# High halves of the patches made by rounding DMAs instead of ScalarE, in a ViT tower kernel on 8 cores

## What was changed

GpSimd gets a new step `cast`, which issues two DMAs from DRAM to `pat_hi`; they read the fp32 patches a second time and write fp16. It stands in the order of steps near the start of each turn, before the embedding of the group before has been followed by much else, and at three hand-chosen places of the prologue. ScalarE's two copies for each of the groups 1 to 7 are gone. GpSimd's subtraction now waits for SyncE's load and for the rounding DMA, and TensorE for the rounding DMA.

```diff
-    embed0 cb0 embed1 norm1 f0 g1 h0 cb1 g0 f1 xn1 xt3 h1 w0 w1 xt2 f2 comb0 h2 xt0 cb2 f3 comb1 h3 w2 ta comb2 tb cb3
+    embed0 cb0 embed1 norm1 f0 g1 h0 cb1 g0 f1 xn1 xt3 h1 w0 w1 xt2 f2 cast comb0 h2 xt0 cb2 f3 comb1 h3 w2 ta comb2 tb cb3
...
-    if kind == "split":
+    if kind in ("cast", "split"):
         return EARLY
...
-    soft0@0 piece4@0 soft1@0 soft2@0 x0@0 piece5@0 z0@0 piece6@0 split@1 x1@0 x2@0 soft3@0 z1@0 soft4@0 conv0@0 z2@0
+    soft0@0 cast@1 piece4@0 soft1@0 soft2@0 x0@0 piece5@0 z0@0 piece6@0 split@1 x1@0 x2@0 soft3@0 z1@0 soft4@0 conv0@0 z2@0
...
-    conv2@0 piece9@0 ga@0 conv3@0 piece10@0 embed0@1 xt2@0 embed1@1 cb0@0 cb1@0 g0@0 norm1@1 g1@0 xt1@0 cb2@0 xt3@0
+    conv2@0 piece9@0 ga@0 conv3@0 piece10@0 embed0@1 xt2@0 embed1@1 cb0@0 cb1@0 g0@0 norm1@1 g1@0 xt1@0 cb2@0 cast@2 xt3@0
...
-    xt3@1 f0@0 ta@2 h0@0 tb@2 f1@0 h1@0 cb0@1 g1@1 cb1@1 g0@1 w0@1 comb0@0 w1@1 f2@0 dt@2 h2@0 w2@1 cb2@1 soft0@2 f3@0
+    xt3@1 f0@0 ta@2 cast@3 h0@0 tb@2 f1@0 h1@0 cb0@1 g1@1 cb1@1 g0@1 w0@1 comb0@0 w1@1 f2@0 dt@2 h2@0 w2@1 cb2@1 soft0@2 f3@0
...
# GpSimd
             def split_lo(g):
 
                 for n, part in enumerate(half_of if g else ()):
-                    pool.wait_ge(patch_hi.sem, patch_hi.at(g, n + 1))
+                    pool.wait_ge(patch_in[n].sem, patch_in[n].at(g, 16))
+                    pool.wait_ge(patch_cast[n].sem, patch_cast[n].at(g, 16))
                     gp.tensor_tensor(pat_lo[:, part], patches[:, part], pat_hi[:, part], ALU.subtract).then_inc(patch_lo.sem, 1)
...
+            def cast_patches(g):
+
+                pool.wait_ge(full.sem("embed1", g - 1), full.at("embed1", g - 1))
+                for n, part in enumerate(half_of):
+                    gp.dma_start(pat_hi[:, part], D["patches"][g][:, part]).then_inc(patch_cast[n].sem, 16)
...
# ScalarE
-            def split_hi(g):
-
-                if g:
-                    act.wait_ge(full.sem("embed1", g - 1), full.at("embed1", g - 1))
-                for n, part in enumerate(half_of if g else first_of):
-                    if g:
-                        act.wait_ge(patch_in[n].sem, patch_in[n].at(g, 16))
-                    else:
-                        act.wait_ge(first_in[n], 16)
-                    A(pat_hi[:, part], patches[:, part], ACT.Copy).then_inc(patch_hi.sem, 1)
...
+            def first_hi():
+
+                for n, part in enumerate(first_of):
+                    act.wait_ge(first_in[n], 16)
+                    A(pat_hi[:, part], patches[:, part], ACT.Copy).then_inc(patch_hi, 1)
...
# TensorE, embed(g, s)
-                pe.wait_ge(patch_hi.sem, patch_hi.at(g, HALVES))
+                for part in patch_cast:
+                    pe.wait_ge(part.sem, part.at(g, 16))
```

More of the change, by code:

```diff
@@ L106, in stage_of @@
     return FRONT
-OTHER_STEPS = ("s", "cb", "glow", "norm", "soft", "conv", "w", "gate", "split", "store", "base", "xn", "keep")
+OTHER_STEPS = ("cast", "s", "cb", "glow", "norm", "soft", "conv", "w", "gate", "split", "store", "base", "xn", "keep")
 MIX_BANKS = 3
@@ L368, in build @@
         patch_in = [Count(sem(f"patches{n}_loaded"), 16, 0) for n in range(HALVES)]
-        patch_hi = Count(sem("patches_hi"), HALVES, KP)
+        patch_cast = [Count(sem(f"patches{n}_cast"), 16, 0) for n in range(HALVES)]
+        patch_hi = sem("patches_hi")
         patch_lo = Count(sem("patches_lo"), HALVES, KP)
@@ L629, in lo @@
                                      ALU.subtract).then_inc(flo_ready.sem, 1)
-            steps = {"split": split_lo, "norm1": norm1, "base": add_base, "oa": sum_squares, "ss": ss, "norm2": norm2}
+            steps = {"cast": cast_patches, "split": split_lo, "norm1": norm1, "base": add_base, "oa": sum_squares, "ss": ss, "norm2": norm2}
             for n in range(PIECES):
@@ L646, in _ @@
             A = nc.scalar.activation
-            def split_hi(g):
-                if g:
-                    act.wait_ge(full.sem("embed1", g - 1), full.at("embed1", g - 1))
-                for n, part in enumerate(half_of if g else first_of):
-                    if g:
-                        act.wait_ge(patch_in[n].sem, patch_in[n].at(g, 16))
-                    else:
-                        act.wait_ge(first_in[n], 16)
-                    A(pat_hi[:, part], patches[:, part], ACT.Copy).then_inc(patch_hi.sem, 1)
-                if g == 0:
-                    act.wait_ge(rest_in, 16)
-                    A(rest_hi, rest_raw, ACT.Copy).then_inc(rest_split, 1)
+            def first_hi():
+                for n, part in enumerate(first_of):
+                    act.wait_ge(first_in[n], 16)
+                    A(pat_hi[:, part], patches[:, part], ACT.Copy).then_inc(patch_hi, 1)
+                act.wait_ge(rest_in, 16)
+                A(rest_hi, rest_raw, ACT.Copy).then_inc(rest_split, 1)
             def hi_a(g, u, out, ready):
@@ L881, in _ @@
             steps = {"bias": decay_rates, "wproj": w1_high, "xn1": xn1, "xn2": xn2, "ta": ta, "tb": tb, "t2a": t2a, "t2b": t2b, "soft0": soft,
-                     "route": route_exp, "split": split_hi, "gate": lambda g: [gated_high(g, k) for k in range(2)],
+                     "route": route_exp, "gate": lambda g: [gated_high(g, k) for k in range(2)],
                      "cpart": cum_parts, "base": norm_residual, "glow": keep_low,
@@ L899, in _ @@
                 steps[f"s{n}"] = lambda g, n=n: y_high(g, n)
-            split_hi(0)
+            first_hi()
             walk(steps)
@@ L913, in _ @@
             for k, part in enumerate(first_of):
-                dve.wait_ge(patch_hi.sem, patch_hi.at(0, k + 1))
+                dve.wait_ge(patch_hi, k + 1)
                 V.tensor_tensor(pat_lo[:, part], patches[:, part], pat_hi[:, part], ALU.subtract).then_inc(patch_lo.sem, 1)
@@ L1374, in first_embed @@
                 for k in range(KP):
-                    pe.wait_ge(patch_hi.sem, patch_hi.at(0, k + 1))
+                    pe.wait_ge(patch_hi, k + 1)
                     products(hi, tok_hi, k, start=(k == 0))
```

## The computation

```python
# x: 128 images, 3 x 224 x 224
patches = _extract_patches(images)                       # (128, 196, 768)
h = jnp.einsum('bnd,hd->bnh', patches, W) + b + pos      # embedding, 192 wide
h = h + attn(_layernorm(h))       # Mamba2 block: in_proj, causal conv of 4 taps, softplus dt,
                                  # selective scan with 6 heads of 64, gate, RMS norm, out_proj, gate, out_w
h = h + ffn(_layernorm(h))        # shared expert plus the best 2 of 3 routed ones, each
                                  # (silu(x @ gate) * (x @ up)) @ down, 192 -> 384 -> 192
```

## Where the time went without the edit

| | before |
|---|---|
| median of 3 executions, us | 506.85 (506.29 to 569.12) |
| the profiled execution: its time, us | 507.48 |
| its span on the slowest core, us | 505.8 |
| spans of the 8 cores, us | 499.6 to 505.8 |
| TensorE busy, share of span | 462.8 us, 91% |
| VectorE busy | 397.9 us, 79% |
| ScalarE busy | 382.1 us, 76% |
| GpSimd busy | 257.3 us, 51% |
| HBM read, written | 24.25 MB, 2.48 MB |
| DMA queue of SyncE's DMAs, share of 16 engines | 17.7% |

### Its profile

One profiled execution on the slowest core, in us unless ns is written; L12 is line 12 of the kernel. 1 busy time (PEld: TensorE's weight loads), 2 busy tenths in 40 slices (PEclk: granted clock), 3 DMA queues, 4 the chain that ended last, 5 costly groups with the idle time before them and its releaser, 6 DMA issues.

```text
span 505.8 us, 11760 instructions; the slowest of 8 cores (499.6 to 505.8 us)
## 1 busy us (share of the span) xinstructions
PE 462.8 (91%) x4184; PEld 327.6 (65%) x4184; DVE 397.9 (79%) x1000; ACT 382.1 (76%) x836; POOL 257.3 (51%) x266
## 2 busy tenths in 40 slices
PE   3857488799999999999999999999999998998995
PEld 2735355566686777776777668666867674765564
DVE  4647689789988997899779995999699978963652
ACT  3379787688779978999699969996999679635531
POOL 4188474336834467446642754465645523852332
PEclk9867769799999999999999999999999999998999
DMA  7954520110023000500050004200200011000100
GB/s 220 306 132 121 167 80 16 47 53 1 1 95 122 1 2 3 211 5 2 2 204 14 1 1 134 84 1 2 97 25 2 3 53 69 3 1 2 54 1 29
DMA packets 11035, 29.96 MB, mean 59 GB/s; under 512 B 1648, under 2 KB 2736, under 8 KB 10976
## 3 DMA queue, kind: packets, MB, share of 16 engines
q1 hardware_dynamic: 10976, 29.20, 17.7%
HBM read 24.25 MB, written 2.48 MB: 53 GB/s over the span
## 4 chain that ended last, share of the span: by engine, by line
PE 69%; DVE 10%; ACT 7%; issue 5%; DMA 4%; POOL 3%; SPq 1%; POOLq 0%; DVEq 0%; ACTq 0%
PE down L1691 5%; PE down L1693 4%; PE down L1692 4%; PE gate L1664 4%; PE mix L1554 4%; PE mix L1577 3%; PE mix L1427 3%; PE gate L1667 3%; PE gate L1665 3%; PE gate L1666 3%; PE up L1667 3%; PE up L1664 3%; PE up L1666 3%; PE up L1665 3%; PE gate L1672 2%
## 5 line engine op out<-in xcount | busy, mean ns | idle before, releaser
L628 POOL TENSOR_TENSOR fh_lo<-fh,fh_hi 128x384 f16<-128x384 f32 (+1 forms) x96 | 92.8, 968 | 126.9 <-ACT fh_hi L855 126.8
L1691 PE MATMUL down<-down_hi,fh_hi 128*128 128x192 f16 (+1 forms) x300 | 74.0, 247 | 2.2 <-DVE acc L1309 1.0
L1693 PE MATMUL down<-down_hi,fh_lo 128*128 128x192 f16 (+1 forms) x300 | 73.8, 246 | 0.0
L1692 PE MATMUL down<-down_lo,fh_hi 128*128 128x192 f16 (+1 forms) x300 | 73.8, 246 | 0.0
L855 ACT ACTIVATE fh_hi<-fh 128x384 f16<-128x384 f32 (+1 forms) x96 | 50.3, 524 | 11.2 <-DVE fh L1295 10.3
L1102 DVE SCALAR_TENSOR_TENSOR conv<-xpad,cols,conv 128x392 f32<-128x392 f32 x72 | 46.0, 639 | 2.8 <-ACT conv L710 1.1
L821 ACT ACTIVATE decay<-cum_all,ncum 98x196 f32<-98x196 f32 x96 | 43.0, 448 | 3.6 <-DVE wgt L1138 3.6
L848 ACT ACTIVATE ft<-gate 128x384 f32<-128x384 f32 (+1 forms) x56 | 27.6, 492 | 21.2 <-PE gate L1672 13.6
L1309 DVE SCALAR_TENSOR_TENSOR acc<-down,comb,acc 128x192 f32<-128x192 f32 (+1 forms) x75 | 28.6, 411 | 18.5 <-PE down L1693 18.0
L1138 DVE SCALAR_TENSOR_TENSOR wgt<-decay,gm 98x588 f32<-98x588 f32 x48 | 39.0, 835 | 2.6 <-ACT decay L822 2.3
L1295 DVE TENSOR_TENSOR fh<-ft,up 128x384 f32<-128x384 f32 (+1 forms) x56 | 31.1, 556 | 9.9 <-ACT ft L848 7.4
(11 more groups left out here) (303 smaller groups left out, 1563.5 us busy)
## 6 DMA issues: line engine op xcount, KB each, us to landing
patches<-in_patches SPq DMA_DIRECT2D x14, 576.0 KB, 5.4
cum_all<-cum_scratch SPq DMA_DIRECT2D x24, 300.1 KB
out<-acc SPq DMA_DIRECT2D x8, 288.0 KB, 4.2
acc<-h SPq DMA_DIRECT2D x7, 288.0 KB, 2.5
patches<-in_patches SPq DMA_DIRECT2D x6, 192.0 KB, 7.1
cum_all<-in_w SPq DMA_DIRECT2D x2, 547.0 KB, 10.1
ft<-in_experts_gate SPq DMA_DIRECT2D x2, 384.0 KB, 3.6
fh<-in_experts_up SPq DMA_DIRECT2D x2, 384.0 KB, 4.1
```

The source lines that it names most:

```text
L628: gp.tensor_tensor(fh_lo[:, e % 2, k, c], fh[:, (t - 1) % 2, c], fh_hi[:, e % 2, k, c], ALU.subtract).then_inc(flo_ready.sem, 1)
L1691: M(out, hi, down_hi[:, w], start=(k == 0), stop=False, skip_group_check=True)
L1692: M(out, hi, down_lo[:, w], start=False, stop=False, skip_group_check=True)
L1693: ins = M(out, lo, down_hi[:, w], start=False, stop=(k == NF - 1), skip_group_check=True)
```

## Expected

The prediction took TensorE to set the pace in the full turns, so only the prologue could gain. From 506.85 us it took 2 us gained from two copies and 1 us lost to DMAs: 505.9 us, range 503.5 to 510.

## Measured

New time over old: 1.0128, so slower.

The change makes the kernel slower: 513.30 us against 506.61 us (medians), a ratio of 1.0128 with a 95% interval of 1.0103 to 1.0153. ScalarE did get lighter, from 382.1 to 367.5 us busy on the slowest core of each profile, and the end came later all the same. Medians here are over all executions, a few of which ran with the cores of a die at a lower clock (the 569.12 us of the kernel before); ratios and intervals leave those out.

What follows compares the result with a forecast made beforehand.

Steps and rivals of the forecast that it cites:

- That the turns are TensorE's, so that nothing changes there: Full turns: TensorE is busy 52.72 of 53 us and sets the pace, so taking copies off ScalarE buys nothing.
- TensorE has none left to give back: Full turns, 206 to 259 us: ScalarE has slack, TensorE has no slack left, so nothing is gained.
- The 1 us gained from each of the copies for groups 1 and 2: Prologue: removing ScalarE's copies at 38.80 and 65.02 us, which delay awaited work, gains 1 us each, 2 us in all.
- The 1 us lost to the traffic of the rounding DMAs: Prologue: group 1's extra 1.18 MB, about 4 us of DMA work, delays weight loads, and GpSimd must issue: 1 us lost.
- The way to the slower side: Prologue: rounding DMAs cost several microseconds each to issue or move data slower; TensorE waits some 4 us, giving 511 us.
- ScalarE's relief is worthless in the turns: Turns: taking 2.2 us of copies a group off ScalarE buys nothing, as ScalarE has slack there.
- the DMA engines have room there: Turns: DMA engines are 19% busy, and the added DMAs have tens of microseconds to land.

## Review

### Why the prediction was wrong

The prediction was next to no change, 505.9 us with a range of 503.5 to 510; the kernel took 513.3 us, 1.3% over the 506.6 before, outside the range. The main cause is that the first rounding DMAs go out in the prologue amid weight loads, which then land late (6.9 us for one that took 3.8), and the first scan depends on them in a roundabout way: 3.7 us by the end of group 0. A smaller, separate part, 2.5 us, is a meeting of two engines in each of four turns. With groups 1 and 2 back on ScalarE and one short VectorE instruction moved, the kernel took 506.27 us against 505.64 for the one before (1.0008, 0.9992 to 1.0023), with the rounding DMAs of the other five groups still there.

- **That the turns are TensorE's, so that nothing changes there,** was half right. A turn is the stretch of some 53 us in which each of the middle groups goes through the pipeline. Taking ScalarE's copies off indeed bought nothing: the kernel just named has 10 us less ScalarE work and the same time. But "TensorE has none left to give back" only bounds the gain. An engine without slack can still be held up, and it was, by 0.63 us in each of four turns. VectorE's multiply of 98x24 took 0.91 us and not 0.18 because GpSimd's subtraction had the port that the two engines share first, and the down products waited 0.68 us for VectorE. With the multiply two places later and all DMAs kept, the turn fell from 54.00 to 53.40 us and the kernel took 509.67 us. This step was missing from the sum altogether: 2.5 us.
- **The 1 us gained from each of the copies for groups 1 and 2** did not come. Where the loads were least disturbed the prologue ended as early as before (three cores at 82.2 to 83.8 us, before 81.2 to 84.7), not 2 us earlier. On all eight cores ScalarE had the running sums written 0.5 to 2.1 us before SyncE stored them, as the store stood behind a weight load in SyncE's list: time saved on ScalarE there could not come through.
- **The 1 us lost to the traffic of the rounding DMAs** is the term that was mis-sized, and the larger of the two errors. The extra 1.18 MB was spread in thought over idle DMA time, about 4 us of work of which a quarter would show. Measured on the slowest core, three weight loads of 384 KB took 6.6 to 7.3 us to land where 3.3 to 4.3 were usual. Group 0's decays began 2.8 us later (mean of the cores), because GpSimd's splits of the pieces, SyncE's next load and the store of the running sums behind it form one chain. Some 0.8 us of that was there before the first rounding DMA was issued, and is scatter between the traces. DMAs of the same size into a buffer where nobody reads them, with ScalarE making group 1's halves as before, gave 512.97 us; without them it was 511.38 us. That shows the two DMAs to be the cause; it doesn't part their transfers from the 1.3 us that GpSimd takes to issue them, which also moves its subtractions against VectorE's work: on three of the eight cores of that kernel the load in question landed in 3.7 to 4.2 us, as usual, and the delay came with a short VectorE multiply of 2.2 to 2.3 us in place of 0.18. GpSimd's power instruction for group 0's RMS norm, a mark for the end of that group, started at 82.7 us before and at 86.4 after (mean of the cores): 3.7 us net where the sum of these two terms had -1.
- **The way to the slower side** was named as late weight pieces with some 511 us, which is above the end of the stated range. Late pieces it was, but not for the reasons given there: two DMAs cost GpSimd 1.3 us to issue, not several each, and over the kernel 5.0 us to landing (median) is no slower than a plain load's 5.6. It was the loads beside them that suffered, and next to these the first pair itself took 8.4 us.
- **Forecast and right:** ScalarE's relief is worthless in the turns, and the DMA engines have room there (22% busy). What remains unsettled is how group 2's share in the prologue, 0.9 of the 3.7 us by the traces, is made up. Group 1's and 2's DMAs together account for the loss (with both undone the mark came at 82.5 us), and with group 1 alone undone the mark stood at 84.8 us, but that kernel had an idle time of GpSimd of its own.

### What to carry to other kernels

A second read of the input is free only where nothing queues behind it: before adding a DMA, find which loads are in flight at that moment and follow the chain behind them through the in-order lists, here to a small store that had nothing to do with the weights. Where the busiest engine has no slack, relieving another can gain nothing there and may lose, so look first for what the change may disturb; and where two engines that share a port start within tens of nanoseconds, an unrelated edit can swap them, which shows as one short instruction with a long duration and was mended here by moving that instruction two places.

### What was not expected of the hardware

- Two instructions on VectorE and GpSimd that need the shared port wait inside their own durations. The order of the starts in the profile doesn't show who got it: in 240 such meetings, in the six traces in which the multiply was not moved, GpSimd's subtraction is always recorded first. In the 106 in which it was ahead by 19 to 31 ns it lost, and in the 134 in which it was ahead by 30 to 47 ns it won. In one case a multiply of 0.76 us took 2.93.
- GpSimd can stand still for no wait that shows. Where the first rounding DMA of the kernel fell to about 60 us, with the fp32 patches being loaded, the idle time before it was 1.4 to 3.8 us on the eight cores with group 1 on ScalarE, and 4.1 to 6.9 us on those of the kernel that also had group 2's rounding DMAs earlier in the list; on all sixteen an 8 KB packet of the instruction queue began 1.7 to 2.1 us before the DMA went out. In the kernel with both groups on ScalarE, whose first rounding DMA comes at 93 to 96 us, it was 0.04 us, and in the changed kernel, where it comes at 33 to 35 us, 0.3. That fetching instructions behind the loads is the cause is read from this coincidence, not tried.
- The same power instruction on GpSimd took 860 ns in turns without rounding DMAs and 875 ns in turns with them, on every core; what makes the 15 ns is not known.
